# Scaled, split keys in zero-filled head tiles, four exponential buffers, and GpSimd's small product moved between its roundings

### What is the reference?

```python
def _fq(x, delta, zp, n_bits):
    xi = _round_ste(x / delta) + zp
    xq = jnp.clip(xi, 0.0, 2.0 ** n_bits - 1.0)
    return (xq - zp) * delta

def _attn(x, ctx, wq, wk, wv, wo, bo, dq, dk, dv, dw):
    ...
    sim = jnp.einsum('bhid,bhjd->bhij', _fq(q, dq, 128.0, 8), _fq(k, dk, 128.0, 8)) * SCALE
    attn = jax.nn.softmax(sim, axis=-1)
    out = jnp.einsum('bhij,bhjd->bhid', _fq(attn, dw, 0.0, 8), _fq(v, dv, 128.0, 8))
    out = out.transpose(0, 2, 1, 3).reshape(b, n, D)
    return out @ wo + bo
h1 = _ln(x, ln1_g, ln1_b)
x = _attn(h1, h1, a1_wq, a1_wk, a1_wv, a1_wo, a1_bo, d_q1, d_k1, d_v1, d_w1) + x
```

### Which lines change?

The integer keys are multiplied by the score scale once and split into three bf16 parts. For every head, 24 rows (3 parts x 8) stand in one 32-row group of a 128-row tile whose other rows are zero, against a query tile in which every head's 8 rows are repeated three times; so `k_st` is no longer masked head by head. The first query tile and the keys of heads 0 to 3 are made by a small placing product and a group mask; all others are zero-filled by DMA and filled with strips that go through DRAM. The exponential needs no scale and no scaled bias. There are four exponential buffers instead of two, TensorE transposes one unit later, VectorE evacuates accordingly, and GpSimd makes the small product of the next unit between the two roundings of this one. Side work moves by a unit or a few.

```diff
-        pexp = arena[:, 0:4 * N].rearrange("p (j q n) -> p j q n", j=2, q=2)
+        pexp = arena[:, 0:8 * N].rearrange("p (r j q n) -> p r j q n", r=2, j=2, q=2)
...
@@ SyncE
+            def fill(b):
+                first = 1 - b
+                n = G4 - first
+                sp.dma_start(q4[:, b, first:, :], zeros[:].unsqueeze(1).to_broadcast([P, n, N])).then_inc(i_fill[b], 16)
+                sp.dma_start(k_st[:, (b * G4 + first) * G4 * N:(b + 1) * H * N].rearrange("p (h n) -> p h n", n=N),
+                             zeros[:].unsqueeze(1).to_broadcast([P, n * G4, N])).then_inc(i_fill[b], 16)
+
+            sp.wait_ge(i_zeros, 1)
+            fill(0)
...
             sp.dma_start(w2[:], ins["L1_xattn_W2"].rearrange("(c p) n -> p c n", p=P)).then_inc(ld["l1b"], 16)
+            fill(1)
+
+            for b in range(B):
+                first = 1 - b
+                sp.wait_ge(q_int, [2, 5][b])
+                sp.dma_start(scr_i[b, 0], qi[:, feat(b)]).then_inc(i_scr[b], 16)
+                sp.wait_ge(i_lo, b + 1)
+                sp.dma_start(scr_i[b, 1:].rearrange("t p n -> p t n"), kparts[:, b]).then_inc(i_scr[b], 16)
+                sp.wait_ge(i_fill[b], 32)
+                sp.wait_ge(i_scr[b], 32)
+                for g in range(G4):
+                    for p in range(PARTS):
+                        at = 32 * g + DH * p
+                        for dst, src in ((q4[at:at + DH, b, first:, :], 0), (k_z[at:at + DH, b, first:, g, :], 1 + p)):
+                            sp.dma_start(dst,
+                                         scr_i[b, src].rearrange("(t g d) n -> g d t n", t=G4, g=G4)[g, :, first:, :])\
+                                .then_inc(i_stk[b], 16)
@@ GpSimd
-            def quantise(i, r, j):
+            def scaled(i, j):
                 u = 2 * i + j
                 pool.wait_ge(a_rec, u + 1)
...
                 pool.tensor_scalar(prec[:, j, :], rsum[:, j, :], rscal[:, 3:4], None, ALU.mult).then_inc(a_scaled, 1)
+
+            def quantise(i, r, j, last=False):
+                u = 2 * i + j
                 pool.wait_ge(a_scaled, u + 1)
...
-                for q in range(2):
-                    w = pool.tensor_scalar(p16[:, r, j, q, :], pexp[:, j, q, :], prec[:, j, q:q + 1], H16,
-                                           ALU.mult, ALU.add)
-                w.then_inc(a_quant, 1)
+                pool.tensor_scalar(p16[:, r, j, 0, :], pexp[:, r, j, 0, :], prec[:, j, 0:1], H16, ALU.mult, ALU.add)
+                if not last:
+                    scaled(i + j, 1 - j)
+                pool.tensor_scalar(p16[:, r, j, 1, :], pexp[:, r, j, 1, :], prec[:, j, 1:2], H16, ALU.mult, ALU.add)\
+                    .then_inc(a_quant, 1)
@@ ScalarE
-            def exps(i, j):
+            def exps(i, r, j):
                 u = 2 * i + j
                 act.wait_ge(a_max, u + 1)
-                nc.scalar.activation(nbias[:, j, :], nmax[:, j, :], ACT.Copy, scale=lgs[:, 0:1]).then_inc(a_bias, 1)
-                act.wait_ge(a_bias, u + 1)
-                if not (isinstance(i, int) and i == 0):
-                    act.wait_ge(a_quant, u - 1)
+                if not (isinstance(i, int) and i < 2):
+                    act.wait_ge(a_quant, u - 3)
                 for q in range(2):
-                    nc.scalar.activation(pexp[:, j, q, :], ps[:, 2 * j + q, :], ACT.Exp,
-                                         bias=nbias[:, j, q:q + 1], scale=lgs[:, 0:1],
+                    nc.scalar.activation(pexp[:, r, j, q, :], ps[:, 2 * j + q, :], ACT.Exp, bias=nmax[:, j, q:q + 1],
                                          accum_out=psums[:, j, q:q + 1]).then_inc(a_exp, 1)
@@ TensorE
             def scores(u):
                 i, j = u // 2, u % 2
-                b = i // H
...
+                b, h = i // H, i % H
+                t, g = h // G4, h % G4
+                if u == 2 * G4:
+                    pe.wait_ge(i_stk[0], 2 * 16 * G4 * PARTS)
+                elif u == 2 * H:
+                    pe.wait_ge(i_stk[1], 2 * 16 * G4 * PARTS)
...
-                    at = b * N + (2 * j + q) * P
-                    mm(ps[:, 2 * j + q, :], qi[:, at:at + P], k_st[:, i * N:(i + 1) * N],
+                    at = (2 * j + q) * P
+                    mm(ps[:, 2 * j + q, :], q4[:, b, t, at:at + P], k_z[:, b, t, g, :],
                        start=True, stop=True).then_inc(a_scores, 1)
...
+            mm(ps[:, 4, :], place_q[:], qi[0:32, feat(0)], start=True, stop=True).then_inc(i_ps, 1)
+            pe.wait_ge(i_lo, 1)
+            for p in range(PARTS):
+                t = mm(ps[:, 5, :], place_k[:, DH * (PARTS - p):DH * (PARTS - p) + P], kparts[0:32, 0, p, :],
+                       start=(p == 0), stop=(p == PARTS - 1))
...
-                if 3 <= u < UNITS + 3:
-                    transposes(u - 3)
+                if 4 <= u < UNITS + 4:
+                    transposes(u - 4)
...
-                if u >= 4:
-                    pv(u - 4)
+                if u >= 5:
+                    pv(u - 5)
@@ VectorE
+            def key_scaled(b):
...
+                ts(kscaled, qt2[:], RND, lgs[:, 0:1], ALU.subtract, ALU.mult).then_inc(q_int, 1)
+            def key_rest(b):
...
+                tt(kscaled, kscaled, kparts[:, b, 0, :], ALU.subtract).then_inc(i_r, 1)
+            def key_low(b):
...
+                tt(kparts[:, b, 2, :], kscaled, kparts[:, b, 1, :], ALU.subtract).then_inc(i_lo, 1)
+            project_quantise(1, 1, 1)
+            key_scaled(0)
+            project_quantise(2, 2, 0)
+            key_rest(0)
+            project_quantise(3, 3, 2)
+            key_low(0)
+            def first_keys(g):
+                ts(k_z[:, 0, 0, g, :], ps[:, 5, :], groupmask[:, g:g + 1], None, ALU.mult).then_inc(i_k0, 1)
...
-            def mask_k0(h):
-                ts(k_st[:, h * N:(h + 1) * N], ki[:, feat(0)], headmask[:, h:h + 1], None, ALU.mult)\
-                    .then_inc(a_mask_hi, 1)
...
-            def mask_k1(i):
-                ts(k_st[:, bass.ds((H + i) * N, N)], ki[:, feat(1)], headmask[:, bass.ds(i, 1)], None, ALU.mult)\
-                    .then_inc(a_mask1, 1)
...
                 row_max(i, 0)
                 row_rec(i - 1, 1)
                 if full:
-                    evacuate(i - 2, 1)
+                    evacuate(i - 2, 0)
                 row_max(i, 1)
                 row_rec(i, 0)
-                evacuate(i - 1, 0)
+                if full:
+                    evacuate(i - 2, 1)
```

More of the change, by code:

```diff
@@ L193, in build @@
         qchain, qclip, q_int = (sem(n) for n in ["qchain", "qclip", "q_int"])
-        a_mask, a_mask_hi, a_mask1 = sem("a_mask"), sem("a_mask_hi"), sem("a_mask1")
-        a_scores, a_max, a_bias, a_exp, a_rec, a_scaled, a_quant, a_T, a_evac, a_pv = (sem("a_" + n) for n in
-            ["scores", "max", "bias", "exp", "rec", "scaled", "quant", "T", "evac", "pv"])
+        i_hi, i_r, i_mid, i_lo, i_place, i_ps, i_q0, i_k0, i_zeros = (sem("i_" + n) for n in
+            ["hi", "r", "mid", "lo", "place", "ps", "q0", "k0", "zeros"])
+        i_scr, i_stk, i_fill = ([sem(n + str(b)) for b in range(B)] for n in ["i_scr", "i_stk", "i_fill"])
+        a_scores, a_max, a_exp, a_rec, a_scaled, a_quant, a_T, a_evac, a_pv = (sem("a_" + n) for n in
+            ["scores", "max", "exp", "rec", "scaled", "quant", "T", "evac", "pv"])
         o_tok, o_T, o_Ts, o_wo = (sem("o_" + n) for n in ["tok", "T", "Ts", "wo"])
@@ L337, in _ @@
                                pattern=[[-1, P]], channel_multiplier=1).then_inc(k_ident, 1)
+            pool.memset(zeros[:].bitcast(F32), 0.0).then_inc(i_zeros, 1)
+            pool.memset(place_q[:], 0.0).then_inc(i_place, 1)
+            pool.memset(place_k[:], 0.0).then_inc(i_place, 1)
+            pool.wait_ge(i_place, 2)
+            pool.wait_ge(k_ident, 4)
+            corner = ident[0:32, 0:32].rearrange("r (g d) -> r g d", g=G4)
+            for p in range(PARTS):
+                pool.tensor_copy(place_q[:].rearrange("r (g c) -> r g c", g=G4)[:, :, DH * p:DH * p + DH], corner)\
+                    .then_inc(i_place, 1)
+            pool.tensor_copy(place_k[:, PARTS * DH:].rearrange("r (g c) -> r g c", g=G4)[:, :, 0:DH], corner)\
+                .then_inc(i_place, 1)
             pool.memset(headmask[:], 1.0).then_inc(k_head, 1)
@@ L408, in _ @@
             block_diagonal(kT1, k1bd)
-            quantise_heads(9, 11)
+            quantise_heads(9, 12)
             rstd_of(2)
-            quantise_heads(11, B * H // 2)
+            quantise_heads(12, B * H // 2 - 1)
+            for r in range(2):
+                for j in range(2):
+                    quantise(B * H - 2 + r, r, j, r == 1 and j == 1)
             l1_constants()
@@ L471, in _, with key_part @@
             norm_out(0)
[L472 to L478, removed]
+            def key_part(n, b):
+                if n == 0:
+                    act.wait_ge(q_int, 3 * b + 1)
+                    nc.scalar.activation(kparts[:, b, 0, :], kscaled, ACT.Copy).then_inc(i_hi, 1)
```

(85 more changed lines are left out.)

113 lines of the change are left out of this document (59 added, 54 removed).

### Where does the old version spend its time?

One profiled execution on the slowest core, in us unless ns is written; L12 is line 12 of the kernel. 1 busy time (PEld: TensorE's weight loads), 2 busy tenths in 40 slices (PEclk: granted clock), 3 DMA queues, 4 the chain that ended last, 5 costly groups with the idle time before them and its releaser, 6 DMA issues.

```text
span 498.2 us, 9629 instructions
## 1 busy us (share of the span) xinstructions
PE 378.1 (76%) x3325; PEld 231.8 (47%) x3325; DVE 336.8 (68%) x678; ACT 261.6 (53%) x557; POOL 147.1 (30%) x235
## 2 busy tenths in 40 slices
PE   3788777777878851635689569987998996898686
PEld 2354444444444531424545435544454543565554
DVE  5799999987899969899554529976560307266330
ACT  2788877776878823334232220014467784477422
POOL 2277666786767844133210000000000000000000
PEclk9799998999889965555699978988799999599999
DMA  3500000000000000000000577200000000000001
GB/s 97 163 3 1 1 2 1 1 1 2 1 0 1 1 1 0 1 1 1 0 3 0 147 189 173 49 8 1 0 1 9 1 2 1 0 3 2 0 1 42
DMA packets 8986, 11.40 MB, mean 23 GB/s; under 512 B 732, under 2 KB 8398, under 8 KB 8654
## 3 DMA queue, kind: packets, MB, share of 16 engines
q1 hardware_dynamic: 8932, 10.87, 8.5%
q10 hardware_dynamic: 16, 0.00, 0.0%
HBM read 8.05 MB, written 2.72 MB: 22 GB/s over the span
## 4 chain that ended last, share of the span: by engine, by line
PE 33%; DVE 20%; issue 18%; ACT 12%; POOL 8%; DMA 5%; DVEq 1%; POOLq 1%; SPq 0%; ACTq 0%
ACT arena L502 6%; PE ps L972 5%; POOL share L368 4%; PE ps L1008 4%; PE ps L993 3%; DMA k_st<-scr_k 3%; PE ps L1025 3%; DVE xmax L1355 3%; DVE nmax L1261 3%; PE ps L1092 2%; PE ps L937 2%; PE ps L712 2%; POOL prec L362 2%; PE ps L974 2%; DVE xhat L1202 2%
## 5 line engine op out<-in xcount | busy, mean ns | idle before, releaser
L502 ACT ACTIVATE arena<-ps,nbias,lgs 128x512 f32<-128x512 f32 x128 | 98.4, 772 | 10.5 <-POOL share L368 7.4
L368 POOL TENSOR_SCALAR share<-arena,prec 128x512 f16<-128x512 f32 x128 | 91.6, 716 | 19.7 <-POOL prec L362 14.5
L350 POOL TENSOR_TENSOR rstd<-vareps,neghalf 128x4 f32<-128x4 f32 x12 | 12.2, 1013 | 242.0 <-DVE vareps L1195 241.9
L1261 DVE TENSOR_REDUCE nmax<-ps 128x2 f32<-128x1024 f32 x64 | 77.7, 1216 | 2.9 <-PE ps L804 2.2
L1466 DVE TENSOR_REDUCE nm<-ps 128x128 f32 (+3 forms) x128 | 54.4, 485 | 19.4 <-PE ps L974 19.1
L804 PE MATMUL ps<-k_st,qi 128*128 128x512 bf16 x128 | 48.8, 405 | 19.9 <-ACT arena L502 17.4
L817 PEld LDWEIGHTS ps<-ident,share 128*128 128x128 f16 x512 | 34.6, 101 | 23.8 <-POOL share L368 11.5
L1274 DVE TENSOR_SCALAR share<-ps 128x1024 bf16<-128x1024 f16 x64 | 43.9, 686 | 2.5 <-PE ps L817 1.9
L817 PE MATMUL ps<-ident,share 128*128 128x128 f16 x512 | 40.9, 225 | 4.6 <-POOL share L368 4.5
L972 PE MATMUL ps<-k_st,q_st 72*128 72x128 bf16 (+3 forms) x128 | 35.5, 328 | 7.4 <-DMA k_st<-scr_k 3.3
L812 PE MATMUL ps<-ki 128*128 128x512 bf16 x128 | 40.0, 396 | 0.0
(11 more groups left out here) (169 smaller groups left out, 748.9 us busy)
## 6 DMA issues: line engine op xcount, KB each, us to landing
q_st<-scr_q SPq DMA_DIRECT2D x6, 384.0 KB
k_st<-scr_k SPq DMA_DIRECT2D x6, 384.0 KB
x<-in_x SPq DMA_DIRECT2D x2, 256.0 KB, 3.1
ffw<-in_L_xattn_ff_w SPq DMA_DIRECT2D x1, 512.0 KB, 4.5
w<-in_L_xattn_W SPq DMA_DIRECT2D x2, 256.0 KB, 4.5
out_x<-x SPq DMA_DIRECT2D x2, 256.0 KB, 2.3
scr_q<-share SPq DMA_DIRECT2D x1, 384.0 KB, 2.6
scr_k<-share SPq DMA_DIRECT2D x1, 384.0 KB, 3.0
```

The source lines that it names most:

```text
L368: w = pool.tensor_scalar(p16[:, r, j, q, :], pexp[:, j, q, :], prec[:, j, q:q + 1], H16, ALU.mult, ALU.add)
L502: nc.scalar.activation(pexp[:, j, q, :], ps[:, 2 * j + q, :], ACT.Exp, bias=nbias[:, j, q:q + 1], scale=lgs[:, 0:1], accum_out=psums[:, j, ...
L1261: nc.vector.tensor_reduce(nmax[:, j, :], ps[:, 2 * j:2 * j + 2, :], AX.X, ALU.max, negate=True)\
```

### What were the times without the change?

| what | value |
|---|---|
| time, median of 3 (lowest to highest) | 502.7 us (494.97 to 503.64) |
| the profiled execution, its span | 499.95 us, 498.2 us |
| busy over the span: PE, DVE, ACT, POOL | 378.1, 336.8, 261.6, 147.1 us |
| first row maximum starts | 16.77 us |
| last evacuation of the first attention ends | 179.48 us |
| busy in 60 to 80 us: PE, DVE, ACT, POOL | 13.62, 19.16, 14.08, 12.33 us |
| busy in 100 to 120 us: PE, DVE, ACT, POOL | 15.19, 15.95, 15.49, 16.37 us |
| DMA in the three slices after 274 us (rows of 1 KB through DRAM) | 147, 189, 173 GB/s |

### What happened to the run time?

Run time went down by 1.7%.

| | before | after |
|---|---|---|
| median (lowest to highest) | 502.04 us (493.76 to 503.64, 10 runs) | 488.36 us (484.2 to 495.06, 10 runs) |
| profiled execution, its span | 499.95, 498.2 us | 491.05, 489.3 us |
| ratio of the times | | 0.9828, 95% interval 0.9773 to 0.9883 |

The ratio counts undisturbed runs alone and gives 8.6 us of 502; the plain medians, which keep all runs, lie 13.7 us apart.

The account below looks back on a forecast made before the run. GpSimd (about 2.06 us per unit) and VectorE (about 2.07) were taken to share the attention's limit. Heads 4 to 31 minus 16 us, 11 us back by head 4, gave about 5 us less: 497 us, range 484 to 510.

Parts of the forecast that it names:

- the two likeliest outcomes: Whole kernel's time: within 2% of the kernel before, chance 0.52, or faster by over 2%, chance 0.33.
- The start: Before the first scores: preparing the keys (scale, three parts, placing product, group mask) makes them about 4 us later than 16.77 us.
- Head 4: Strips through DRAM queue behind weights and 4.6 MB of zeros, landing at 48 us; 11 us back, the start's 4 included.
- Masks: VectorE in the first self-attention: 14 masks of 0.33 us and 16 of 0.44 us removed, 11.7 us.
- the price of a unit on VectorE: First self-attention: 1.22 + 0.17 + 0.69 us, about 2.07, stays, so units without side work hardly speed up.
- the prediction's other reason: Attention stage, 2.54 us per unit: two exponential buffers can't absorb VectorE's side work; the gain includes side work absorbed.
- pace of 4.45 us per head: Heads 4 to 31 of the first self-attention: 4.45 us each instead of 5.03, minus 16 us.
- The other side: Slow zeros and half-microsecond small transfers hold head 4 until 65 us, clock falls; about 514 us; slower by over 2%: 0.15.

### Why was the prediction right, and where its reasons were not?

**Main cause.** The change took 18.1 us out of heads 4 to 31 (144.7 to 126.6 us) and gave 12.7 us back before head 4; 5.4 us were left of it at the attention's end. The 18.1 us are two gains. In heads 4 to 15 the masks had kept VectorE busy 58.4 of 62.0 us; with 28 masks put back into the changed kernel, VectorE's work in that stretch rose by 9.3 us, the stretch from 51.4 to 63.1 us, and the median from 488.4 to 499.5 us (the ratio to the kernel before only from 0.983 to 0.988).

In heads 16 to 31, where no mask ever ran, the stage is deeper by one unit at every hand-over: four exponential buffers, GpSimd's product between its roundings, and transposes and evacuations a unit later. Put in order, the 18.1 us are: 8.9 between the kernel before and the changed kernel with two buffers and GpSimd's old order, which has no masks, less work on ScalarE and the later transposes (7.0 of them in heads 4 to 15, 1.9 in heads 16 to 31), 5.9 for two more buffers, 3.2 for GpSimd's new order.

Undone singly in the changed kernel, heads 4 to 31 took 3.2 us more without GpSimd's order, 12.0 us more with transposes and evacuations a unit earlier, 3.3 us more with a bias product of 0.20 us; two buffers with the product first cost 9.1 us more. These don't add up to the gain, because the parts need one another: with two buffers put back alone the kernel took 551.3 us, and four buffers with GpSimd's order in the kernel before gave 508.9 us against 501.7, slower. Not separated is what ScalarE's shorter exponentials (683 ns, before 772) give; the bias product was tested at 0.20 us and not at its old 0.29.

**The time.** Forecast were 497 us, in 484 to 510, from a median of 502.7; that is 5 to 6 us less. The measured 488.4 us lie inside, the direction holds, and the ratio says 8.6 us less. The interval of the ratio, 0.977 to 0.988, lies on both sides of 2%, so it doesn't decide between the two likeliest outcomes that were named (within 2%, with a chance of 0.52, and faster by more, 0.33). The forecast was for the attention alone, and there the profile shows 5.4 us less. That it came so close is partly luck: the gain was 2 us larger than forecast and the loss 2 us larger too, and another 3.5 us came from the part behind the attention.

**The start.** The keys were said to cost 4 us before the first maximum. It was 3.7 us (20.39 against 16.73).

**Head 4.** Strips landed at 48 us were forecast, from 4.6 MB of zeros in the one queue behind the weights, two hops and 24 small transfers. TensorE's wait for the strips ended at 46.4 us, and head 4's maxima began at 47.47 instead of 34.79 us: 12.7 us where the sum had 11, since the kernel before began head 4 at 34.79 us and not at about 37. The mechanism is shown: with the zeros of batch 1 moved behind the strips of batch 0, and nothing else, head 4 began at 39.33 us and the kernel took 483.7 us, 0.957 of the kernel before. The 24 small transfers cost 0.34 us each to issue, 8.1 us in all, in either order. On queues the Trainium skill says in "DMA: Bandwidth & Descriptors", section "Queues, rings and completion order", that an engine consumes the descriptors of a ring in ring order; the trace agrees, since the first write to DRAM took 5.03 us to issue and the second 7.25 us to land with the zeros in front, and 0.50 and 5.09 us with the zeros behind, so that the key parts were down at 28.4 instead of 36.3 us.

**Masks.** They were priced at 11.7 us for 30. The 25 of them that ran in heads 4 to 15 took 9.9 us; the busy time of VectorE there fell by 8.8 us and the stretch by 10.6 us. Right in size.

**The step that failed: the price of a unit on VectorE.** The prediction added 1.22 + 0.17 + 0.69 us to 2.07 us, found the same limit there as on GpSimd, and concluded that units without side work would hardly speed up. VectorE's mean durations can't be added so. Its timeline of the kernel after, one unit and the start of the next:

```profile
162.66 1.21 DVE L1354 TENSOR_REDUCE nmax<-ps 128x2 f32<-128x1024 f32 x1
163.79 0.15 DVE L1361 RECIPROCAL rsum<-psums 128x2 f32<-128x2 f32 x1
163.87 0.69 DVE L1367 TENSOR_SCALAR share<-ps 128x1024 bf16<-128x1024 f16 x1
164.48 1.22 DVE L1354 TENSOR_REDUCE nmax<-ps 128x2 f32<-128x1024 f32 x1
```

Each begins before the end of the one in front: 1.13 + 0.08 + 0.61 = 1.82 us from unit to unit. The Trainium skill, "Perfetto Trace Analysis", section "Optimizing Scalar/DVE Operations", says that about half of the access overhead seen in an instruction's profiled latency, the write acknowledgement, overlaps with the next instruction; the trace agrees that they overlap, by about 0.08 us at each of these three. So VectorE had room, and in units without side work GpSimd was the slower of the two. GpSimd's timeline before and after:

```profile
164.06 1.46 POOL L368 TENSOR_SCALAR share<-arena,prec 128x512 f16<-128x512 f32 x2 [0.24 <-POOL prec L362]
165.61 0.29 POOL L362 TENSOR_SCALAR prec<-rsum,rscal 128x2 f32<-128x2 f32 x1
166.14 1.46 POOL L368 TENSOR_SCALAR share<-arena,prec 128x512 f16<-128x512 f32 x2 [0.24 <-POOL prec L362]
```

```profile
163.50 0.69 POOL L414 TENSOR_SCALAR share<-arena,prec 128x512 f16<-128x512 f32 x1
164.27 0.29 POOL L405 TENSOR_SCALAR prec<-rsum,rscal 128x2 f32<-128x2 f32 x1
164.64 0.69 POOL L417 TENSOR_SCALAR share<-arena,prec 128x512 f16<-128x512 f32 x1
165.43 0.69 POOL L414 TENSOR_SCALAR share<-arena,prec 128x512 f16<-128x512 f32 x1
```

Before, GpSimd waited 0.24 us for its own product, 2.08 us per unit (164.06 to 166.14); after, the other unit's rounding fills that wait, 1.93 us (163.50 to 165.43). ScalarE wasn't far behind before: its bias product and two exponentials came at 1.91 us from unit to unit where they stood back to back.

The shorter unit on GpSimd is the smaller part of the 7.5 us that heads 16 to 31 gained. With GpSimd's old order put back alone they took 1.7 us more, at 2.09 us per unit again. With two buffers put back as well they took 3.8 us more on top, and ScalarE waited 20.7 us in them for GpSimd's roundings, where it waited 1.1 us after the change (5.0 us before it, with more work of ScalarE's own). So the prediction's other reason, that more buffers absorb the side work, was right and the larger one; it didn't see that with the new order of GpSimd the buffers need the transposes a unit later. Its pace of 4.45 us per head for heads 4 to 31 came out at 4.52 us (126.6 / 28), but the pace before, given as 5.03 us (the whole stage, 162.7 us for 32 heads, gives 5.08), was 5.17 in these heads; the gain was 18.1 us, not 16.

**Not forecast: the rest of the kernel.** It took 318.7 us before and 315.2 us after, with the same instructions. Over the ten profiled kernels of this study, which all share it, it took from 312.0 to 320.8 us, at granted clocks in it from 0.86 down to 0.82 (the kernel before 0.83, after 0.85). One place shows on the chains, 32 products of the feed-forward, 5.47 us before and 3.84 us after. The windows of just these products, before and then after, in the columns of the result's windows:

```profile
259.55:265.02 5.47, 5.47 (x34) 5.47 (x34) 0.55 (x1) 0.78 (x1) 0.00 (x0) 0.69 0.02 3
```

```profile
253.97:257.81 3.84, 3.84 (x33) 3.84 (x34) 0.54 (x1) 0.78 (x1) 0.00 (x0) 1.00 0.02 4
```

Before, TensorE was granted 0.69 of full speed there, a mixture of its levels of 1.2 and 2.4 GHz; after, 2.4 GHz throughout. In both kernels it had been granted full speed in the 4 us just before, in which it was busy for about half (2.66 of 4.55 us, and 2.08 of 3.97). That is 1.6 of the 3.5 us. No run isolates the clock, so whether the change favours it or it falls so by chance stays open.

**The other side**, 514 us through zeros at the slow rate and strips at half a microsecond each, didn't come: the zeros of batch 1 went out with and behind the last loads at 328 to 365 GB/s, and the strips were issued at 0.34 us each. The clock did fall in the stall, to a granted 0.68 between 36 and 47.47 us, in which TensorE was busy for 1.07 us, but over heads 4 to 15 it was 0.97 again, as before the change.

### What carries over to other kernels?

Read an engine's cost per unit from start to start in its timeline, not from the sum of its mean durations; here the difference, 1.82 against 2.07 us, hid that GpSimd was the slower engine and that a shorter unit there could pay. Before a pipeline is deepened at one hand-over, list the hand-overs behind it: GpSimd's new order needed both two more buffers ahead of it (551 us without) and a unit more of distance behind it (502 us without). And put bulk transfers that are needed late behind the small ones that are needed soon: 2.6 MB of zeros in front of the strips cost 8.1 us at head 4.

### What was not expected of the hardware?

- Two exponential buffers with the product between the roundings made the unit 3.1 us, a closed ring of ScalarE, VectorE and GpSimd, and the whole kernel 63 us slower than the changed one, where I had expected 5 to 18 us.
- The same code after the attention varied by 8.8 us (312.0 to 320.8 us) between profiles, as much as the change is worth; only stretches between landmarks could tell effects of 3 us apart.
- Zero-filling by DMA from one 1 KB row per partition ran nearly as fast as the last weight loads, or as fast: the DMA view shows 272 to 313 GB/s while the zeros of batch 0 went out (7.5 to 13.5 us) and 345 to 365 at the end of those of batch 1, against 337 to 361 for the last loads of the kernel before.
- A scale read from a tile made a ScalarE instruction 0.09 us longer, at both sizes seen: 772 ns with it and 683 without for the exponentials of 128x512, 292 and 203 ns for the bias product of 128x2.
